# Counting node degrees on one core: 6 of 14 edge tiles in each block as sign stairs made on ScalarE

**Profile.** One profiled execution on the slowest core, in us unless ns is written; L12 is line 12 of the kernel. 1 busy time (PEld: TensorE's weight loads), 2 busy tenths in 40 slices (PEclk: granted clock), 3 DMA queues, 4 the chain that ended last, 5 costly groups with the idle time before them and its releaser, 6 DMA issues. The chain is left out here.

```text
span 4102.8 us, 67269 instructions
## 1 busy us (share of the span) xinstructions
PE 2951.5 (72%) x20826; PEld 2101.5 (51%) x20827; DVE 2469.6 (60%) x7438; ACT 1236.8 (30%) x2741; POOL 1585.3 (39%) x1664
## 2 busy tenths in 40 slices
PE   2541788886988888483048885149999996998798
PEld 2440455553664555273047774126776774666444
DVE  6956888773444443466124444669887773678454
ACT  1202122331421001031123332136554441433554
POOL 1010777771027777321721112656555442333000
PEclk9655689998989999786579997559999998898899
DMA  4103444442035554354421112653333225011000
GB/s 136 77 29 120 128 144 135 159 158 75 23 123 159 160 159 143 112 174 160 143 83 62 66 64 81 209 189 107 99 99 89 82 81 173 29 42 37 27 23 27
DMA packets 242287, 429.53 MB, mean 105 GB/s; under 512 B 34308, under 2 KB 181303, under 8 KB 236825
## 3 DMA queue, kind: packets, MB, share of 16 engines
q0 software_dynamic: 71904, 196.05, 16.0%
q1 hardware_dynamic: 155552, 175.03, 13.0%
q10 hardware_dynamic: 14620, 55.77, 3.7%
HBM read 313.04 MB, written 113.68 MB: 104 GB/s over the span
## 5 line engine op out<-in xcount | busy, mean ns | idle before, releaser
L1132 POOL DMA_INDIRECT scr<-xn_table,src_i x392 | 373.5, 953 | 340.3 <-PE psum L977 221.1
L1132 POOL DMA_INDIRECT scr<-h_table,src_i x392 | 371.5, 948 | 326.5 <-issue 324.4
L1132 POOL DMA_INDIRECT xnT<-xn_table,src_i x392 | 375.2, 957 | 257.5 <-issue 222.2
L977 PE MATMUL psum<-scr 128*128 128x128 f16 (+1 forms) x3136 | 318.5, 259 | 89.0 <-issue 82.1
L977 PEld LDWEIGHTS psum<-scr 128*128 128x128 f16 (+1 forms) x3136 | 297.4, 153 | 131.3 <-issue 99.2
L759 ACT ACTIVATE scr<-scr,agg 128x128 f16<-128x128 f16 x710 | 252.2, 395 | 80.3 <-DVE scr L742 73.7
L2756 PE MATMUL psum<-scr,xnT 128*128 128x128 f16 x2544 | 198.8, 234 | 64.2 <-issue 58.6
L984 DVE SCALAR_TENSOR_TENSOR agg<-psum,agg 128x256 f32 (+1 forms) x196 | 95.1, 485 | 234.5 <-PE psum L971 215.0
L740 DVE TENSOR_SCALAR scr<-iota,agg 128x128 f16<-128x128 bf16 x710 | 223.9, 318 | 9.0 <-PEq L3044 9.0
L789 PE MATMUL psum<-xnT,agg 128*128 128x512 f16 x637 | 223.9, 389 | 0.6 <-DVE agg L726 0.6
L2756 PEld LDWEIGHTS psum<-scr,xnT 128*128 x2544 | 177.6, 104 | 82.4 <-issue 68.9
(11 more groups left out here) (499 smaller groups left out, 7063.8 us busy)
## 6 DMA issues: line engine op xcount, KB each, us to landing
adjacency_table<-agg ACTq DMA_DIRECT2D x13, 1568.0 KB, 6.3
scr<-adjacency_table ACTq DMA_DIRECT2D x13, 1568.0 KB, 7.5
scr<-expert_rows SPq DMA_DIRECT2D x106, 128.0 KB, 2.0
expert_results<-scr POOLq DMA_DIRECT2D x106, 128.0 KB, 2.1
scr<-xnT_table SPq DMA_DIRECT2D x98, 128.0 KB, 3.1
xnT<-xnT_table SPq DMA_DIRECT2D x2, 5376.0 KB, 22.6
agg<-in_L_ffn_W SPq DMA_DIRECT2D x16, 512.0 KB, 9.7
x_table<-scr SPq DMA_DIRECT2D x14, 512.0 KB, 3.1
```

What stands on the lines that cost most here:

```text
L977: last = pe.matmul(bank[b][:, s, :], lhs, hot[:, hot_b, t, :], start=(t == 0 and n == 0), stop=(t == CT - 1 and n == pieces - 1))
L1132: g.indirect_dma_start(out=rows[:, u, t, :], out_offset=None, in_=table, in_offset=bass.IndirectOffsetOnAxis(ap=index(t), axis=0)).then_in ...
```

**Old kernel.**

| | us |
|---|---|
| median of 3 runs | 4109.37 |
| the profiled execution | 4104.44 |
| its span in the trace | 4102.8 |
| start of the first comparison of `count_degrees` | 55.86 |
| start of the first instruction of VectorE in `list_edges` | 260.43 |

**Task.**

```
xn = _layernorm(x, axis=-1)
...
deg = jax.ops.segment_sum(ones, col, num_segments=n_nodes)      # col: destinations of the edges, and one loop per node
dis = jnp.where(deg > 0, deg ** (-0.5), 0.0)
norm = dis[row] * dis[col]
```

**Patch.** In each block, 8 of the 14 columns keep their places from VectorE. For the other 6 ScalarE makes a stair in place of a row with a single one: sign(j - 0.5 - low) for j = 0 to 128, which is -1 up to low and +1 above it. The difference of two neighbouring elements is 2 where j = low and 0 elsewhere. TensorE multiplies the six stairs with the same tiles of the high part into a second region of bank 7 (`differences`, 49 x 129), and `list_edges` takes the differences once at the end, halves them, adds them to the counts and writes the sum back to PSUM for `scale_by_degrees`. The row 0 to 129 from which the stairs are made (`upward`) comes from an iota on GpSimd; VectorE subtracts 0.5 from it and makes the negated low parts (`minus_low`) before its first comparison.

```diff
--- before.py
+++ after.py
@@ count_degrees
+BTS = 6
...
-    tiles, places = part.take([2, BT, NT], BF16), part.take([2, BT, P], BF16)
+    tiles, places = part.take([2, BT, NT], BF16), part.take([2, BT - BTS, P], BF16)
+    stairs, upward, minus_low = part.take([2, BTS, P + 2], BF16), part.take([P + 2]), part.take([ET])
...
+    stair_ready, steps_made = c.sem("count_stairs_ready"), c.sem("count_stairs_made")
...
-    counts = c.psum[0:NT, 7, 0:P]
+    counts, differences = c.psum[0:NT, 7, 0:P], c.psum[0:NT, 7, P:2 * P + 1]
...
-        for out, dst, width in ((tiles, c.dst_high, NT), (places, c.dst_low, P)):
-            last = v.tensor_tensor(out[:, n % 2, :, :], c.iota16[:, 0:width].unsqueeze(1).broadcast_to([P, BT, width]),
-                                   dst[:, ds((s * BLOCKS + n) * BT, BT)].unsqueeze(2).broadcast_to([P, BT, width]),
+        for out, dst, width, count in ((tiles, c.dst_high, NT, BT), (places, c.dst_low, P, BT - BTS)):
+            last = v.tensor_tensor(out[:, n % 2, :, :], c.iota16[:, 0:width].unsqueeze(1).broadcast_to([P, count, width]),
+                                   dst[:, ds((s * BLOCKS + n) * BT, count)].unsqueeze(2).broadcast_to([P, count, width]),
                                    ALU.is_equal)
...
+        def stair_blocks(a, s, n):
+
+            a.wait_ge(used, s * BLOCKS + n)
+            for t in range(BTS):
+                last = a.activation(stairs[:, n % 2, t, 0:P + 1], upward[:, 0:P + 1], ACT.Sign,
+                                    bias=minus_low[:, ds((s * BLOCKS + n) * BT + BT - BTS + t, 1)])
+            last.then_inc(steps_made, 1)
...
         def _(v):
+            v.wait_ge(stair_ready, 1)
+            v.tensor_scalar(upward, upward, 0.5, None, ALU.subtract).then_inc(stair_ready, 1)
+            v.tensor_scalar(minus_low, c.dst_low, -1.0, None, ALU.mult).then_inc(stair_ready, 1)
             with v.Fori(0, NS) as s:
...
         def _(a):
+            a.wait_ge(stair_ready, 3)
+
             def step(s):
+                stair_blocks(a, s, 0)
+                stair_blocks(a, s, 1)
                 a.wait_ge(vec, s * PER + 3)
                 a.activation(rstd, rstd, ACT.Sqrt).then_inc(root, 1)
+                for n in range(2, 5):
+                    stair_blocks(a, s, n)
                 a.wait_ge(vec, s * PER + PER)
                 a.activation(c.x_all[:, ds(s * TS, TS), :], xn, ACT.Copy)
+                for n in range(5, BLOCKS):
+                    stair_blocks(a, s, n)
                 a.wait_ge(turned, s + 1)
...
         def _(pe):
 
+            pe.matmul(differences, c.zeros[:, 0:NT], c.zeros[:, 0:1].broadcast_to([P, P + 1]), start=True, stop=False,
+                      skip_group_check=True)
...
-                    for t in range(BT):
-                        last = pe.matmul(counts, tiles[:, n % 2, t, :], places[:, n % 2, t, :], start=False, stop=False,
-                                         skip_group_check=True)
+                    for t in range(BT - BTS):
+                        pe.matmul(counts, tiles[:, n % 2, t, :], places[:, n % 2, t, :], start=False, stop=False,
+                                  skip_group_check=True)
+                    pe.wait_ge(steps_made, s * BLOCKS + n + 1)
+                    for t in range(BTS):
+                        last = pe.matmul(differences, tiles[:, n % 2, BT - BTS + t, :], stairs[:, n % 2, t, 0:P + 1],
+                                         start=False, stop=False, skip_group_check=True)
                     last.then_inc(used, 1)
...
         def _(g):
+            g.iota(upward, pattern=[[1, P + 2]], base=0, channel_multiplier=0, allow_small_or_imprecise_dtypes=True
+                   ).then_inc(stair_ready, 1)
             at = 0
@@ list_edges
+    stair_sums, stair_counts = part.take([P + 1])[0:NT, :], part.take([P])[0:NT, :]
+    stair_steps = c.sem("stair_steps")
...
-            step.done(v.tensor_copy(counts, c.psum[0:NT, 7, 0:P]))
+            v.tensor_copy(stair_sums, c.psum[0:NT, 7, P:2 * P + 1]).then_inc(stair_steps, 1)
+            v.wait_ge(stair_steps, 1)
+            v.tensor_tensor(stair_counts, stair_sums[:, 1:P + 1], stair_sums[:, 0:P], ALU.subtract).then_inc(stair_steps, 1)
+            v.wait_ge(stair_steps, 2)
+            step.done(v.scalar_tensor_tensor(counts, stair_counts, 0.5, c.psum[0:NT, 7, 0:P], ALU.mult, ALU.add))
+            step.wait()
+            v.tensor_copy(c.psum[0:NT, 7, 0:P], counts)
             v.wait_ge(made, 1)
```

**Estimate beforehand.** The prediction took `count_degrees` to be bound by VectorE, with ScalarE nearly free. Its terms summed to -21.2 us, 4083 from the profiled 4104.4 and 4088 from the median of 4109.4; range 4073 to 4108.

**Outcome.** Change in run time: -0.62%.

The changed kernel has a median of 4084.16 us (4080.65 to 4087.96, 4 runs) beside 4109.09 for the kernel before (4106.85 to 4113.02, 4 runs): a ratio of 0.9938, 95% interval 0.9923 to 0.9953, 24.9 us faster. The forecast was 4088, from a sum of -21.2.

The account below looks back on a forecast made before the run.

Parts of the forecast that it names:

- comparisons: VectorE's 56 pairs in `count_degrees`: each block loses 768 elements, a pair falls from 2.74 to 1.94 us; -44.8 us.
- start, wait for the iota: Stage start: VectorE and ScalarE wait for GpSimd's new iota, so the first comparison comes at about 64.9 us; +9.1 us.
- normalisation of step 0: VectorE's first step: the normalisation now comes later and meets fewer large GpSimd iotas, losing 2.4 instead of 5.9 us; -3.5 us.
- wait ahead of block 7: VectorE waits 1.65 us in each step for TensorE's block 5, behind the 14 transposes; +9.6 us after earlier waits.
- turned weights: Before step 3 stairs of blocks 0 and 1 stand behind ScalarE's weight copies; VectorE's wait grows 1.7 to 5.6 us; +3.9.
- end of the stage: The last ScalarE copies stand behind block 7's stairs, so the next phase starts 6.2 us after the last comparison; +3.6 us.
- `list_edges`: Start of the next phase: one copy of 0.28 us becomes four instructions with three waits; +0.9 us.
- ScalarE hides under VectorE: Each step: ScalarE's 17.7 us, 20.3 in steps 0 to 2, stay under VectorE's 22.8 us, by 2 to 5 us.
- the sign of `list_edges` at 238 to 242 us: What would show the forecast in the trace: the phase after `count_degrees` starting at 238 to 242 us.
- TensorE's clock comes up before the transposes: Rival, chance 0.13: closer blocks raise the clock, the 1.65 us wait per step goes, 11.6 us more gain, 4076 us.
- The rival that makes ScalarE the bound: Stairs on ScalarE decide the stage: kernel slower, 4108 to 4125 us (0.14), or bound by little, 4095 to 4107 (0.17).
- t: ScalarE's time per stair from start to start: forecast 0.29 us, ScalarE decides from 0.377, gain gone at 0.44.

**Why the prediction was right.**

Term by term, forecast against the trace:

| term of the sum | forecast | measured | from |
|---|---|---|---|
| comparisons | -44.8 | -44.1 | 56 pairs, from start to start without the waits 2.730 us each before and 1.943 now; 1220 ns for 1024 elements, forecast 1214 |
| start, wait for the iota | +9.1 | +8.8 | first comparison at 64.38; this trace is 0.25 ahead at the barrier |
| normalisation of step 0 | -3.5 | -3.5 | 8.25 to 4.56, and 0.23 more of waiting |
| wait ahead of block 7 | +9.6 | +4.9 | seven waits, 6.9 us, less the 2.0 of before |
| turned weights | +3.9 | +3.6 | 5.36 less 1.73 |
| end of the stage | +3.6 | +3.5 | 6.04 less 2.56 |
| `list_edges` | +0.9 | +0.9 | masks 1.15 behind the first copy, before 0.21 |
| sum | -21.2 | -25.9 | |

The masks came 26.3 us earlier, 0.25 of it from ahead of the stage; the terms account for that within 0.2 us. All but two stand within 0.3 us of their forecast, and the comparisons are 0.7 off. What bounds the stage, which places take the gain back, and that ScalarE hides under VectorE were as forecast. One reading of before was wrong at no cost: GpSimd's 11.63 us of "issue" are not free of other engines, since their first 3.2 us are the barrier. VectorE stands at the same barrier, so the price of the start is the same.

The one term that was mis-sized is the wait ahead of block 7. I took the transposes as they were in step 5 of before, mostly at the lower clock, in all seven steps. In four of seven the clock was up from their start, and the wait was 0.5 us instead of 1.65. For that the sign of `list_edges` at 238 to 242 us was missed, by 5 us. That is the rival "TensorE's clock comes up before the transposes", which had 0.13: it is half true. With blocks that stand closer the clock came up earlier, but in some steps only, and not yet for block 4. That the distance alone did it isn't shown: ahead of the transposes TensorE was as busy in step 1, where the clock was late (3.28 of 3.50 us), as in step 5, where it wasn't (3.23). The products of zeros show the rest of that rival's gain. My argument against it, that the clock stayed low with TensorE busy for three quarters of a stretch, was a good reading of before, but said nothing of what closer blocks would do.

The rival that makes ScalarE the bound had the right form and the wrong t: at 0.293 us a stair lies under the 0.377 from which ScalarE would decide. Nine stairs at the same t showed that the bound is real, and near.

**What to carry to other kernels.**

When work moves off the bound engine, list every place at which another engine stands in the same chain, and take each one's price from its own row: here the six other terms, one of them a gain, took back 18 of 44 us, and a plan for the next edits was in them. Ask also what the denser work does to TensorE's clock; and a new wait at the start of a stage deserves a look at what the engine waited for is doing at that moment.

**What was not expected of the hardware.**

Six products of zeros in a gap of TensorE, 2.2 to 2.8 us of added work in each step, made the stage 6.5 us shorter, since blocks and transposes behind them then ran at 2.4 GHz. The same stage, with its steps moved by 0.3 to 2.7 us, lost 2.7 us to a clock that came up later in them.

GpSimd's first iota behind another kind of instruction came only after 11.3 to 12.4 us in all ten traces. Some 3.2 us of that are the barrier; for the 8.1 to 9.2 us behind it the profile shows no wait. And a VectorE instruction that GpSimd holds up for 2.18 us need not hold up the one behind it, which started 0.22 us later; with the iotas out of its way it took 0.17 us.
